# Moving one memset from VectorE to GpSimd, and one bias load into the opening loads

### What does this kernel compute?

```python
for l in range(L):
    x = x + _attn(_ln(x, ln1_w[l], ln1_b[l]), wq[l], wk[l], wv[l], wo[l], bq[l], bk[l], bv[l], bo[l])
    h = _ln(x, ln2_w[l], ln2_b[l])
    moe = _token_moe if l % 2 == 0 else _seq_moe
    x = x + moe(h, gate_w[l], gate_b[l], e_w1[l], e_b1[l], e_w2[l], e_b2[l])
```

### Which lines change?

Three things move. The zero fill of the query side of `stack` for odd items leaves VectorE's `fill(1)` and becomes an instruction of GpSimd behind the first slot of step -1. The load of `b2_all` for the first expert layer leaves the last place behind the expert weight pieces on ScalarE's queue, and is issued in the opening, right behind the load of the rest of x. It counts on `later_ld`, whose total rises by 16, and the wait for it ahead of the first experts is gone; the second layer's load now brings `bias_ld` to 16.

```diff
-        SMALL, LATER = 4 * 16, 9 * 16
+        SMALL, LATER = 4 * 16, 10 * 16
...
             dve.wait_ge(expert_ld[0], 32 * E)
-            dve.wait_ge(bias_ld, 16)
...
-            dve.wait_ge(bias_ld, 32)
+            dve.wait_ge(bias_ld, 16)
...
-            nc.gpsimd.memset(stack[:, 0, :, 0].bitcast(F32), 0.0).then_inc(qstack_ok, 1)
-            run_steps(pool, pool_slot, *RUNS[0])
+            def fill(par):
+                nc.gpsimd.memset(stack[:, par, :, 0].bitcast(F32), 0.0).then_inc(qstack_ok, 1)
+
+            fill(0)
+            run_steps(pool, behind(pool_slot, -1, [lambda: fill(1)]), *RUNS[0])
...
             act.dma_start(x_all[:, 8:NT], x_dram[:, 8:NT]).then_inc(x_rest, 16)
+            act.dma_start(b2_all[:], e_b2[:, 0].partition_broadcast(P)).then_inc(later_ld, 16)
...
-            def output_bias():
-                act.dma_start(b2_all[:], e_b2[:, 0].partition_broadcast(P)).then_inc(bias_ld, 16)
-
-            run_steps(act, behind(act_slot, 0, [loaded, *others, output_bias]), *RUNS[0])
+            run_steps(act, behind(act_slot, 0, [loaded, *others]), *RUNS[0])
...
                 nc.vector.memset(stack[:, par, :, 1].bitcast(F32), TWO_ONES).then_inc(kstack_ok, 1)
-                if par:
-                    nc.vector.memset(stack[:, par, :, 0].bitcast(F32), 0.0).then_inc(qstack_ok, 1)
```

### What does the profiler show before the change?

One profiled execution on the slowest core, in us unless ns is written; L12 is line 12 of the kernel. 1 busy time (PEld: TensorE's weight loads), 2 busy tenths in 40 slices (PEclk: granted clock), 3 DMA queues, 4 the chain that ended last, 5 costly groups with the idle time before them and its releaser, 6 DMA issues.

```text
span 1143.1 us, 34934 instructions
## 1 busy us (share of the span) xinstructions
PE 1012.9 (89%) x10453; PEld 789.0 (69%) x10453; DVE 875.4 (77%) x2669; ACT 773.9 (68%) x1913; POOL 703.0 (61%) x1050
## 2 busy tenths in 40 slices
PE   3799999999999999998189999189999999989996
PEld 2566677666677766765189999156666666669986
DVE  5699999999989888887645555178899889856665
ACT  2677777777777777776067778157777777655554
POOL 3466666666667888887623332667888887433331
PEclk8999999999999999999589999589999999999999
DMA  5343212222212222221122222244322222100000
GB/s 159 107 120 82 55 51 56 54 53 56 52 51 63 65 67 67 68 66 37 56 59 70 71 67 63 69 126 124 91 67 70 69 63 61 44 2 15 20 19 24
DMA packets 120711, 73.73 MB, mean 64 GB/s; under 512 B 10736, under 2 KB 115568, under 8 KB 120560
## 3 DMA queue, kind: packets, MB, share of 16 engines
q1 hardware_dynamic: 101552, 51.59, 16.7%
q10 hardware_dynamic: 14912, 11.88, 3.7%
q0 software_dynamic: 4096, 8.40, 2.6%
HBM read 21.68 MB, written 11.60 MB: 29 GB/s over the span
## 4 chain that ended last, share of the span: by engine, by line
PE 31%; DVE 7%; issue 5%; POOL 3%; DMA 3%; ACT 2%; SPq 1%; POOLq 0%; DVEq 0%; ACTq 0%
PE bank L1220 10%; PE bank L1209 9%; DVE wide L616 3%; PE bank L348 2%; DMA stack<-mT 2%; PE bank L393 1%; POOL y_got L944 1%; PE bank L315 1%; PE bank L375 1%; PE bank L334 1%; DVE f_all L795 1%; PE bank L311 1%; ACT prob L503 1%; PE bank L1281 1%; PE bank L381 1%
## 5 line engine op out<-in xcount | busy, mean ns | idle before, releaser
L616 DVE TENSOR_REDUCE wide<-bank 128x2 f32<-128x512 f32 (+1 forms) x576 | 388.7, 678 | 83.7 <-PE bank L307 68.5
L503 ACT ACTIVATE prob<-bank 128x512 f32<-128x512 f32 x576 | 336.8, 592 | 84.8 <-PE bank L329 66.2
L900 POOL TENSOR_SCALAR_AFFINE_SELECT prob<-prob 128x512 f32<-128x512 f32 x384 | 246.1, 647 | 95.5 <-ACT prob L503 93.8
L348 PE MATMUL bank<-prob,vaug 128*32 128x256 f32 (+1 forms) x3072 | 165.3, 333 | 5.2 <-issue 3.9
L1240 POOL COPY w_job<-w_s 128x512 f32 x104 | 66.0, 635 | 154.2 <-PE bank L1209 153.5
L315 PE MATMUL bank<-stack 126*128 126x256 bf16 x768 | 147.8, 273 | 0.0
L334 PE MATMUL bank<-stack 128*128 128x256 bf16 x768 | 146.8, 272 | 0.9 <-ACT prob L503 0.9
L1220 PE MATMUL bank<-w_job,prob 128*128 128x128 f32 x1088 | 139.0, 276 | 1.9 <-issue 1.6
L1231 ACT ACTIVATE prob<-bank,b_job 128x128 f32<-128x128 f32 (+1 forms) x416 | 132.0, 400 | 8.6 <-PE bank L1209 7.8
L348 PEld LDWEIGHTS bank<-prob,vaug 128*32 128x32 f32 x3072 | 81.5, 109 | 78.6 <-issue 46.6
L1220 PEld LDWEIGHTS bank<-w_job,prob 128*128 128x128 f32 x1088 | 131.3, 192 | 5.5 <-issue 4.5
(11 more groups left out here) (186 smaller groups left out, 2029.4 us busy)
## 6 DMA issues: line engine op xcount, KB each, us to landing
stack<-parts SPq DMA_DIRECT2D x576, 64.0 KB
w_s<-e_w ACTq DMA_DIRECT2D x32, 256.0 KB, 3.1
oT<-x_routed SPq DMA_DIRECT2D x72, 64.0 KB, 1.8
y_routed<-oT SPq DMA_DIRECT2D x36, 128.0 KB, 1.9
stack<-mT SPq DMA_DIRECT2D x192, 4.0 KB
out<-x_all SPq DMA_DIRECT2D x16, 128.0 KB, 1.8
b_all<-e_b ACTq DMA_DIRECT2D x2, 512.0 KB, 4.0
x_routed<-hk,x_at POOLq DMA_INDIRECT x64, 2.3
```

Of the source, the lines that this page charges most:

```text
L348: m = nc.tensor.matmul(o, w, (prob0, prob1)[kb][:, g % 2, h], start=kb == 0, stop=kb == 1, skip_group_check=True)
L503: nc.scalar.activation(o, s, ACT.Exp, scale=SCALE).then_inc(exp_done, 1)
L616: nc.vector.tensor_reduce(o, s, AX.X, ALU.max, negate=True).then_inc(max_done, 1)
L900: nc.gpsimd.affine_select(out=t, in_=t, compare_op=ALU.is_ge, fill=0.0, base=0, pattern=[[0, HG], [1, P]], channel_multiplier=-1).then_inc ...
```

### How fast was the old version?

| | |
|---|---|
| median of 3 runs | 1144.67 us (1143.67 to 1144.85) |
| profiled execution, its own time | 1144.85 us |
| its span in the trace | 1143.1 us |
| TensorE matmul busy | 1012.9 us (89%) |
| VectorE busy | 875.4 us (77%) |
| ScalarE busy | 773.9 us (68%) |
| GpSimd busy | 703.0 us (61%) |
| mean granted TensorE clock | 0.967 of full speed |

### What did the forecast say?

It took TensorE as the bound past the start, and in the first 21 us one chain from the first normalised pair to the stack loads. Sum: 1144.7 + 0.3 - 0.1 = 1144.9 us, range 1143.0 to 1147.0.

### Faster or slower?

Slower: a run takes 0.60% more time than it did.

The changed kernel takes 1150.63 us (median of 4, 1149.14 to 1152.04) against 1144.17 us before (median of 4). The ratio is 1.0060, 95% interval 1.0048 to 1.0073: slower by 0.6%, about 6.5 us. The execution that the profile shows took 1157.45 us of its own, with a span of 1155.7 us, more than any of the timed ones; so it is read here for where the time starts to differ, and the size is taken from the timed runs.

A forecast was written before the change was run, and what follows sets the result against it.

The forecast's parts named there:

- the bias load's cost: In the opening, 512 KB queued behind 1.5 MB of x: 1.9 us more full load, 0.3 us later start of the scores.
- The prediction's strongest case for slower: In the opening, bias load holds stack loads for 1.9 us, TensorE starts at its lower clock: 1147.5 us; slower 0.08.
- The fill: In the opening, the moved memset, 1.80 us on GpSimd, fits its 6.09 us idle gap: the move gives 0.
- The VectorE time that is freed: In the opening, 1.76 us of VectorE is already slack, as xn at 17.52 had waited 3.36 us for GpSimd: 0.
- The bias wait that now includes the load: First met by TensorE at 23.67 us, long after the bias load would land: costs 0.

### Why was the prediction wrong?

**What it said.** No change: 1144.9 us in a range of 1143.0 to 1147.0, with 0.08 for slower. It came out slower, by 6.5 us.

**The main cause is that the new place of the bias load holds ScalarE.** In the changed kernel ScalarE's instruction that starts the 512 KB bias load, right behind the one for 1.5 MB of x, lasts 10.38 us. ScalarE runs its program in order, so its table load and the first xT wait behind it. The table load starts 10.37 us late; 3.03 us of that go into the time that ScalarE had been idle ahead of xT. The first xT comes at 16.14 us instead of 8.89, the first scores at 27.60 instead of 20.28, and the rest of the kernel follows that much later. With the bias load alone moved, the same hold was 9.04 us, the first scores came 6.0 us later, and the kernel took 1151.51 us against 1144.78. With the bias load alone moved, but issued ahead of the x load, the bias load was issued in 0.46 us and the x load in 0.90, and the kernel took 1144.48, ratio 0.9996 (0.9986 to 1.0006): no loss that can be told. So the order of two issues on one queue is worth the whole result.

**The step that failed is the one on the bias load's cost.** The prediction counted what the load takes from the DMA engines (1.9 us at 270 GB/s, of which it passed on 0.3 us), and what its issue costs where it was taken out (0.39 us). The cost of the issue where it was put in is no term of its sum: it stood at nothing, without a reason. What the runs show in its place is 9.04 to 10.38 us of ScalarE, on the chain to the first scores, which come 6.0 to 7.3 us later.

The profile before had a warning in SyncE's rows. The issue of a load of 2 KB that comes third behind 384 KB of x took 0.73 us there and the 8 KB one behind it 1.79 us, against 0.42 to 0.47 us for SyncE's first five issues:

```profile
4.34 0.73 SPq L1536 DMA_DIRECT2D ln_s<-ln  x1
...
5.12 1.79 SPq L1536 DMA_DIRECT2D gw_s<-gate_w  x1
```

The Trainium skill, "Perfetto Trace Analysis", section "DMA Instruction — HWDGE (DVE, Sync)", says that the span shown for such an instruction runs from the end of its waits through the wait for the descriptor generator and the generation itself, and that the sequencer is free only after it. By that rule a long issue is time taken from the engine, and the traces agree: in all three kernels with a load behind the x load, ScalarE's next instruction starts 0.03 us after the held issue ends.

**What the hold depends on, as far as the runs show.** It is not the held load's own size: a load of 8 KB in that place was held 8.64 us, and that kernel took 1149.22 us against 1145.09. It is not the total on the queue either, as the other order has the same total. It goes with the x load ahead: behind 0.5 MB of x in place of 1.5 MB the bias load was issued in 0.60 us, though the DMA engines moved up to 366 GB/s a few us later. Three things about the x load changed there together, and the runs do not part them: its bytes and rows, with them all that is ahead on the queue, and the form of its issue (with 1.5 MB it follows an instruction MOVE_SHAPE and lasts 0.89 us, with 0.5 MB there is none and it lasts 0.46 us). In the three kernels with a hold it ended 3.6 to 3.9 us before the x load landed. Why the issue is held was not measured and stays open.

**The other way was named with the wrong mechanism.** The prediction's strongest case for slower was that the bias load holds back the stack loads by its full 1.9 us. The sharing is real and small: with the bias load ahead of x the first scores came 0.70 us later than before, by a wait for stack loads, where 0.3 us had been put. It does not move the time by anything that can be told (1144.48 us against 1144.78).

**The fill: its price was missed, and that this left no mark on the changed kernel is luck.** The prediction took the fill on GpSimd as free, because GpSimd is idle for 6.09 us there and the VectorE time that it saves is slack. Both hold: with the fill alone moved GpSimd still has 5.53 us idle behind it. But it looked at GpSimd's gap alone and not at what VectorE does in it: the fill starts at 7.22 us, and VectorE's two xn operations, on the chain, last 1.80 and 1.60 us instead of 0.34 each. With the fill alone moved the first scores came 1.34 us later, and the time was 1145.72 us against 1144.78, ratio 1.0007 (0.9997 to 1.0017), too wide an interval to show or exclude a loss of that size. With GpSimd's fill waiting until xn was written, the pair took 0.60 us again. In the changed kernel this costs nothing, since ScalarE is held until 14.7 us anyway. Both slowed operations end at 9.1 to 9.2 us, just after the fill's end at 9.02. The Trainium skill, "SBUF — State Buffer", section "Who interferes with whom", says that VectorE and GpSimd share a pair of ports as an exclusive lock, that a tensor_scalar operation can enter a two-port mode in which it needs them, and that the one that comes second waits for the whole instruction of the first. The traces agree in the times, though they do not show the mode of the operation. VectorE's memsets were not slowed: 1.76 us beside GpSimd's 1.80 us fill at 3.8 us, as alone.

**What the gains came to.** The VectorE time that is freed did nothing: xn of the second item waits for GpSimd either way, 3.36 us before and 5.43 us with the fill alone moved. The bias wait that now includes the load cost nothing that can be seen: with the bias load ahead of x, which has the same wait, no loss was measured.

### What carries over to other kernels?

Price a DMA issue in the place where it will stand, on its engine and behind what is on that engine's queue: here an engine that computes did best to issue its 1.5 MB load last, and nothing behind it until the critical work was started. Where two issues must follow each other, try the smaller load first; here that order alone was worth about 7 us. When work moves to an idle engine, look at what the other engines do in that gap, VectorE beside GpSimd above all.

### What did the runs show of the hardware that was not expected?

- A DMA issue on ScalarE's queue that comes right behind a load of 1.5 MB in rows of 512 bytes took 8.64 to 10.38 us, for 8 KB as for 512 KB; the 1.5 MB load's own issue took 0.9 us. Behind 0.5 MB, whose issue also has another form, it took 0.60 us.
- The two xn operations took 1.80 and 1.60 us beside GpSimd's memset, 0.34 each without it, while VectorE's memsets beside one kept their 1.76 and 0.91 us.
- A load of 1 MB in the attention stage, where TensorE hardly idles, came with a wait of 3.66 us for a stack load and a granted clock of 0.57 from 97 to 104 us; that kernel took 5.0 us more by the medians, of which some 0.4 us had come in the opening.
